# Attention: the low half of the first bank's probabilities computed on POOL in place of DVE

## What was changed

Bank 0's subtraction is issued on POOL, ahead of the other three, and is gone from DVE. One semaphore that POOL alone raises, four times in each batch, takes the place of the two. TensorE's and ACT's waits count on it.

```diff
-        st_full, exp_done, plo_done = a.sem("st_full"), a.sem("exp_done"), [a.sem(f"plo_done{i}") for i in range(2)]
+        st_full, exp_done, plo_done = a.sem("st_full"), a.sem("exp_done"), a.sem("plo_done")
...
                     nc.gpsimd.tensor_tensor(p_lo[:, bi % 2, j, :], p_f[:, j, :], p_hi[:, bi % 2, j, :],
-                                            ALU.subtract).then_inc(plo_done[1], 1)
+                                            ALU.subtract).then_inc(plo_done, 1)
...
                 def both(nxt, cur, prev, after):
                     for s in range(GB):
-                        for j in range(1, 4):
+                        for j in range(4):
                             staged(low_probs, cur, prev, s, 1, j)
                             if j == 1 and s == 0 and masked and nxt is not None:
                                 ctx_low(nxt)
...
                     for j in range(4):
-                        if j == 0:
-                            pe.wait_ge(plo_done[0], n + 1)
-                        else:
-                            pe.wait_ge(plo_done[1], 3 * n + j)
+                        pe.wait_ge(plo_done, 4 * n + j + 1)
...
                         act.wait_ge(st_full, kk + 1)
-                        if j == 0:
-                            wait_pos(act, plo_done[0], n)
-                        else:
-                            wait_pos(act, plo_done[1], 3 * (n - 1) + j)
+                        wait_pos(act, plo_done, 4 * (n - 1) + j + 1)
                         wait_pos(act, av_done, kk - 7)
...
-                def low_probs(gr, bi, j):
-                    h, par = gr
-                    n = GB * (2 * h + par) + bi
-                    dve.wait_ge(exp_done, 4 * n + j + 1)
-                    nc.vector.tensor_tensor(p_lo[:, bi % 2, j, :], p_f[:, j, :], p_hi[:, bi % 2, j, :],
-                                            ALU.subtract).then_inc(plo_done[0], 1)
-
...
                         staged(stats, cur, prev, s, 4, 0)
-                        staged(low_probs, cur, prev, s, 1, 0)
                         staged(stats, cur, prev, s, 4, 1)
```

## What the kernel has to compute

```
x = x + tanh(g_xattn[l]) * attention(layernorm(x), ctx, ctx, mask in layer 0)
x = x + tanh(g_ffn[l]) * experts(layernorm(x))

attention: Q, K, V = split_heads(q @ Wq.T), split_heads(ctx @ Wk.T), split_heads(ctx @ Wv.T)
           attn = softmax(Q K^T / sqrt(16));   return merge_heads(attn V) @ Wo.T + bo
```

## The kernel as it stood

| | |
|---|---|
| time, median of 3 runs | 1542.05 us (1541.98 to 1545.08) |
| profiled execution: its own time, its span | 1544.36 us, 1542.6 us |
| PE busy | 1344.6 us (87%) |
| DVE busy | 971.0 us (63%) |
| ACT busy | 947.4 us (61%) |
| POOL busy | 631.9 us (41%) |
| 75 to 350 us: PE, DVE, ACT, POOL busy; clock | 249.12, 225.83, 186.34, 151.50 us of 275; 0.92 |
| 600 to 860 us: PE, DVE, ACT, POOL busy; clock | 234.16, 205.20, 175.90, 137.17 us of 260; 0.96 |
| p_lo on POOL (L413) | 192 operations, 223.9 us, mean 1185 ns |
| p_lo on DVE (L726) | 64 operations, 674 to 1252 ns, median 745 ns |

### Profiler output for the unedited kernel

One profiled execution on the slowest core, in us unless ns is written; L12 is line 12 of the kernel. 1 busy time (PEld: TensorE's weight loads), 2 busy tenths in 40 slices (PEclk: granted clock), 3 DMA queues, 4 the chain that ended last, 5 costly groups with the idle time before them and its releaser, 6 DMA issues. The chain is left out here.

```text
span 1542.6 us, 40372 instructions
## 1 busy us (share of the span) xinstructions
PE 1344.6 (87%) x14068; PEld 1077.4 (70%) x14068; DVE 971.0 (63%) x2216; ACT 947.4 (61%) x1899; POOL 631.9 (41%) x480
## 2 busy tenths in 40 slices
PE   0489899977999956989999569999799999999997
PEld 0277778865666634777778446666588888888886
DVE  8278788976666744877889875555344444444443
ACT  2276677745777733666678356666466666666664
POOL 6255666521555541655556307710022222323222
PEclk9899999966999977999999579999899999999998
DMA  7445453303500005433342129976787778878782
GB/s 219 96 97 100 102 118 84 71 1 113 159 0 0 0 7 110 91 71 70 70 97 44 55 84 316 311 251 201 256 245 216 239 225 236 236 232 239 218 247 69
DMA packets 125910, 215.78 MB, mean 140 GB/s; under 512 B 17060, under 2 KB 106854, under 8 KB 113767
## 3 DMA queue, kind: packets, MB, share of 16 engines
q1 hardware_dynamic: 110240, 197.28, 44.2%
q0 software_dynamic: 14304, 16.93, 5.8%
q10 hardware_dynamic: 1256, 0.03, 0.1%
HBM read 149.14 MB, written 66.89 MB: 140 GB/s over the span
## 5 line engine op out<-in xcount | busy, mean ns | idle before, releaser
L413 POOL TENSOR_TENSOR att_p_lo<-att_p_f,att_p_hi 128x512 f16<-128x512 f32 x192 | 223.9, 1185 | 222.1 <-ACT att_p_hi L652 222.1
L1572 POOL DMA_INDIRECT out<-exp_y,exp_dest x78 | 120.9, 1550 | 330.5 <-issue 292.9
L1653 ACT ACTIVATE exp_h_f<-exp_hid,exp_b 128x256 f32<-128x256 f32 x312 | 148.1, 475 | 161.2 <-PE exp_hid L264 129.4
L1702 DVE TENSOR_TENSOR exp_h_lo<-exp_h_f,exp_h_hi 128x256 f16<-128x256 f32 x312 | 129.7, 426 | 166.3 <-ACT exp_h_hi L1655 166.3
L718 DVE TENSOR_REDUCE att_neg_mx<-att_score 128x4 bf16<-128x512 f32 x256 | 163.9, 682 | 40.9 <-PE att_score L498 40.9
L651 ACT ACTIVATE att_p_f<-att_score_t 128x512 f32<-128x512 f32 x256 | 154.5, 603 | 30.4 <-PE att_score_t L520 29.8
L262 PE MATMUL exp_hid<-exp_xt_hi,exp_w 128*128 128x256 f16 x624 | 171.1, 274 | 1.9 <-DMA exp_w<-w_split 1.9
L263 PE MATMUL exp_hid<-exp_xt_lo,exp_w 128*128 128x256 f16 x624 | 171.1, 274 | 0.0
L262 PE MATMUL exp_out<-exp_w,exp_h_hi 128*128 128x256 f16 x624 | 170.7, 274 | 0.3 <-DVE exp_h_lo L1702 0.2
L264 PE MATMUL exp_hid<-exp_xt_hi,exp_w 128*128 128x256 f16 x624 | 171.0, 274 | 0.0
L264 PE MATMUL exp_out<-exp_w,exp_h_lo 128*128 128x256 f16 x624 | 170.4, 273 | 0.0
(11 more groups left out here) (266 smaller groups left out, 3963.4 us busy)
## 6 DMA issues: line engine op xcount, KB each, us to landing
exp_w<-w_split SPq DMA_DIRECT2D x78, 1024.0 KB, 5.2
qk<-att_qk SPq DMA_DIRECT2D x32, 512.0 KB, 5.1
disp_raw<-L_w SPq DMA_DIRECT2D x16, 1024.0 KB, 8.9
w_split<-disp_cut SPq DMA_DIRECT2D x16, 1024.0 KB, 5.2
early_q_st<-qk SPq DMA_DIRECT2D x96, 128.0 KB, 4.3
att_k_st<-qk SPq DMA_DIRECT2D x48, 256.0 KB, 4.1
sorted<-ffn_blank SPq DMA_DIRECT2D x1, 10140.0 KB, 33.8
exp_xg<-sorted SPq DMA_DIRECT2D x39, 260.0 KB, 3.7
```

Source lines behind the costliest of these rows:

```text
L413: nc.gpsimd.tensor_tensor(p_lo[:, bi % 2, j, :], p_f[:, j, :], p_hi[:, bi % 2, j, :], ALU.subtract).then_inc(plo_done[1], 1)
L1653: nc.scalar.activation(h_f[:, f % SLOTS, :], hid[f % SLOTS][:, 0:TILE], ACT.Gelu_apprx_tanh, bias=b1[par][:, f:f + 1])
```

## On the chip

New time over old: 1.0042, so close to no change.

The changed kernel takes 1548.68 us (median of 20 runs; the kernel before beside it 1542.0 us). The ratio is 1.0042, with a 95% interval of 1.0029 to 1.0054: 6.6 us slower. Ratio and difference leave out one run of each kernel that took far longer than the rest (3461.58 us changed, 1662.26 us before). The profiled execution took 1547.05 us, its span is 1545.3 us; the profiled execution of the kernel before took 1544.36 us, so that the two traces differ by 2.7 us and not by 6.6.

What follows compares the result with a forecast made beforehand. The prediction took TensorE to bound both attention stretches, with a recurring wait for POOL at the centring. It summed 1542 + 15 (later bank) - 2 (DVE's give-back) + 1.5 (clock) to about 1556.5 us, range 1549 to 1565.

Steps and rivals of the forecast that it cites:

- its recurring stop: Where POOL centres the next group's x, ending a group's second step: TensorE stands still 1.10 us for the last bank.
- The direction, slower: Whole kernel: slower by over 0.2%, given a chance of 0.87.
- the largest term: POOL behind the centring: TensorE's bank comes one subtraction later, 12 places x 1.24 us, 14.9 us added.
- The give-back of DVE: TensorE's waits for DVE: little returned, 1.4 us in the second layer, estimated 2 us over both layers.
- The prediction's strongest rival: DVE's order behind TensorE's queue: 0.8 us relief in 64 steps returns a third, 17 us; ends about 1540 us.
- The clock term: Behind TensorE's longer stops: a lower clock may cost some more, put at 1 to 2 us.

## Afterwards

### Why the prediction was wrong

The main cause of the 6.6 us: POOL's queue behind the centring, the two POOL operations on 128x1024 that prepare x for the next group, once in four steps. The added subtraction (the low half of the exponentials of bank 0) puts 1.12 us in front of the bank (the last of a batch's four) for which TensorE waits there. The same change takes away two meetings of a DVE subtraction with POOL's operations, each of which had cost POOL 0.45 us. What is left, 0.21 to 0.24 us in eleven of twelve places and 0.67 us in one, lengthens TensorE's waits from 13.2 to 15.0 us in the profiled executions. The rest goes, as an estimate, with the clock (below).

- That TensorE sets the pace, and that its recurring stop stands behind the centring, was right. With the two centring operations put into idle times of POOL, each by itself, and nothing else changed, the kernel took 1523.16 us, 19.0 us less than before. The direction, slower, was right too.
- The step that failed is the largest term: the bank would come one subtraction of 1.24 us later in 12 places, 14.9 us. It came 0.23 us later (0.67 in one place), and the waits grew by 1.8 us. The price had been read from operations that were slowed by the very DVE work that the change removes: the four subtractions in 4.95 us held one meeting with DVE, and the first centring operation of 2.34 us the other. Unslowed they take 1.12 us each and 1.89 us. With DVE doing its subtraction all the same, beside POOL, the bank did come 1.11 us later (9.45 us after the start of the centring in place of 8.34), and the kernel took 1571.08 us, 28.2 us more than before. The first meeting lay open in the lines that were read: the subtraction that the prediction took to be done ahead of the centring began at 220.88 us and ended at 221.70, 0.58 us after the centring had begun. The queue had been seen rightly; what was missed is that the change shortens it elsewhere.
- The give-back of DVE, 2 us, was mis-sized: it was sought in TensorE's waits for DVE, and it came through POOL's speed. With DVE's subtraction simply left out, and nothing more on POOL, the kernel took 1526.73 us, 16.2 us less. With POOL doing bank 0 in every step but the one behind the centring it took 1533.22 us, 8.9 us less; with POOL doing it in that step alone 1559.47 us, 17.3 us more. The sum of the last two, +8.4 us, is near the measured +6.6.
- The prediction's strongest rival, that DVE's order of work sets more of the pace than is seen, is not how it gives back. With the centring operations apart, DVE or POOL doing bank 0 makes 1523.16 or 1521.52 us, ratios of 0.9872 and 0.9873 with intervals of 0.002 to either side: no difference is seen.
- The clock term, 1 to 2 us, had the right sign and was put too small. The mean granted clock, given to three places, fell from 0.936 to 0.934; as a rough estimate 0.004 of the time more at 1.2 GHz, about 6 us, costs about 3 us. Runs at one clock say the same: at 0.934 the kernel before took 1543.82 to 1545.24 us (7 runs), the changed one 1547.05 and 1548.25 us, about 3 us more. The two profiled executions are such a pair, 2.7 us apart and with 7 stretches at 1.2 GHz in the attentions each, so that they show the waits and not the clock's part. Which stops bring the clock down in the other executions is not shown. For larger shifts the term was further off: adding POOL's part alone lengthened the waits by 11.4 us and the kernel by 28.2 us, at a clock of 0.930.
- Open: the two parts alone, +28.2 and -16.2 us, make +12.0 us, not 6.6. In the kernel with both subtractions DVE's took 1110 ns on the mean in the second layer, so that they meet POOL's in the other steps too; whether that is the difference was not tried. Nor was ACT's new wait on POOL (5.4 us in 7 places) taken away by itself. With the centring apart and bank 0 on POOL it was still there, 4.9 us in 4 places, and the kernel was no slower than with bank 0 on DVE, where it was absent.

The Trainium skill, page "SBUF — State Buffer", section "Who interferes with whom", states that a DVE instruction with two SBUF inputs contends with a GpSimd instruction that reads SBUF. The same page of the Trainium skill, section "Summary: rules for kernel authors", has it that the second to issue blocks until the first finishes. The trace agrees that they contend: DVE's subtraction ran from 220.88 to 221.70 us, the centring began on POOL at 221.12 us, and it took 0.45 us longer than without. The two ran side by side for 0.58 us, so a block for the whole of it is not what these lengths show.

### What to carry to other kernels

When work moves from one engine to another, read the price of the receiving engine's operations from instances that do not overlap the work being moved. The minimum and the mean of equal instructions, and long instances matched with what the other engine was at, show it. A queue that runs late at one regular place should be costed there item by item, both what is put in and what is taken away. Two long operations of an engine whose results are not needed soon do better apart, in its idle times, than in one piece ahead of urgent ones: here that was worth 19.0 us, three times what the change moved.

### What the runs showed of the hardware

- A DVE subtraction with both inputs in SBUF (0.68 us alone, 0.82 and 0.93 us here) lengthened a POOL operation beside it by 0.45 us: 2.34 in place of 1.89 us on 128x1024, and 4.95 in place of 4.50 us for four subtractions. DVE was held as well: whether its subtraction began 0.15, 0.24 or 0.32 us before the centring, while POOL still ran the subtraction ahead of it, it took 0.74, 0.82 or 0.90 us and ended 0.58 to 0.59 us after the centring's start.
- A tiny operation can pay too. In the kernel before, DVE's copy of two numbers in each partition takes 0.16 us as a rule, but beside a long POOL operation it took 1.43 us and ended with it, at 210.06 and 210.04 us:

```profile
207.92 2.12 POOL L421 TENSOR_TENSOR early_ctx_lo<-att_ctx_f,early_ctx_hi 128x1024 f32 x1 [1.66 <-ACT early_ctx_hi L638]
...
208.63 1.43 DVE L766 TENSOR_SCALAR keep_stats<-att_agg 128x2 f32 x1
```

With POOL busier, in the changed kernel, the mean of 63 such copies was 574 ns in place of 373.

- Stops of TensorE went with more time than their length: its waits for POOL's subtractions grew by 24.6 us from the fastest kernel to the slowest, the time by 49.6 us. Behind a stop of 1.10 us matmuls started every 0.21 us in place of 0.11 us for a while (1.2 GHz in place of 2.4). The mean granted clock was 0.930 in the slowest kernel against 0.9385 in the fastest, and the attentions had 12 stretches at 1.2 GHz against 1. Not every stop of 1.1 us was followed by one: the kernel before has such a stop at eleven of twelve centrings, and the clock fell at five of them.
